# A twelve-stage decoder on one core: the combining step of the narrow attentions put into the Block of the stage that follows it, with the first part of that stage's norm interleaved

## The chip, the core and the metric

The kernel runs on one core of a Trainium2 chip. The core has a matrix engine (TensorE, PE in the rows; PEld is its loading of weights), a vector engine (VectorE, DVE), an engine for functions of one input (ScalarE, ACT), a general one (GpSimd, POOL) and one that here only issues transfers (SyncE, SP). Each has its own instruction stream, runs it in order, and waits for the others at semaphores. The metric is the device time of one launch in microseconds (us), lower is better. The kernel before took 1652.84 us in the median of three runs (1642.66 to 1654.35).

## The reference

The input `x` is 8 sequences of 256 tokens with 128 features, the context 8 sequences of 512 tokens. Four layers follow, each an attention, an attention over the context and a feed-forward step, all of the form `x = x + f(layernorm(x))`:

```
def _layernorm(x, axis=-1, eps=1e-05):
    m = jnp.mean(x, axis=axis, keepdims=True)
    v = jnp.var(x, axis=axis, keepdims=True)
    return (x - m) / jnp.sqrt(v + eps)
...
x = x + _L0_xattn_ref(_layernorm(x), ctx_1024, ...)      # 16 heads of 8, 512 keys
x = x + _L0_ffn_ref(_layernorm(x), ...)                  # 8 experts, 2 of them per token
...
x = x + _L2_xattn_ref(_layernorm(x), ctx_1024, ...)      # 16 heads of 8, 512 keys
x = x + _L2_ffn_ref(_layernorm(x), ...)                  # quantised gate, up and down
x = x + _L3_attn_ref(_layernorm(x), ...)                 # 16 heads of 8, causal, 256 keys
x = x + _L3_xattn_ref(_layernorm(x), ctx_1024, ..., mask, ...)   # causal, 256 keys, gated
x = x + _L3_ffn_ref(_layernorm(x), ...)                  # three low-rank blocks
```

The four attentions written out here are the narrow ones of the title. Each ends with `(sum of probs times v) / (sum of probs)`, in the last one times a sigmoid gate, then the product with the output matrix, its bias and the residual.

## The kernel before, in words

`x` lies transposed in `xT`, 128 features by 2048 tokens, in fp32, and is handled in four tiles of 512 tokens (`NT`). All scratch buffers of a stage are cut by a `Carver` out of one tensor `arena`, so stages share its space. PSUM has eight banks, `ps[:, 0..7, :]`, of 512 columns.

A stage is a `Block`: one function for each engine, whose instructions run in the written order. Waits and increments of named semaphores are written by hand (`g["added"].at(n)` is the n-th increment in this use). At the end of a Block all engines meet at a barrier, and the next Block's instructions start behind it. No planner and no scheduler decide the order.

A stage begins with a norm (class `Norm`, L209). For each tile: `mean` (L222), a PE product with a matrix of 1/128, into one bank; `centre` (L252) on DVE, `xT` minus that bank; `squares` (L241) on ACT; `variance` (L227), four PE products that give 128x1 columns; `deviation` (L246) on ACT; `invert` (L258) on DVE; `spread` (L232), four PE products; `scale` (L263) on DVE, which writes `xn`. `norm_pe` (L276) puts the four means first, then variances and spreads in turn. Helpers record some lines for several operations: L206 is the line of variance, of spread and of other small products, told apart by their operands (`mean_w,arena` is variance, `ident,small` is spread).

`narrow_attention` (L3261) runs a Block with the projections (`project`, L739, which has a norm and its own order of PE work) and the attention itself, and then calls `combine` (L1815), a Block of its own. There PE sums the denominators (L1838) and the numerators (L1847), ACT copies the numerators to SBUF (L1879), DVE inverts the denominators (L1900), PE spreads them (L1863), and then for each tile t: DVE multiplies (`quotient`, L1904), POOL multiplies by the gate where there is one (L1915), PE applies the output matrix (`out_proj`, L1872), and DVE adds bias and residual into `xT` (`add`, L1891). The names used below: q0 to q3 are the quotients, out0 to out3 the output products, add0 to add3 the residuals, mean0 to mean3 and c0 to c3 the means and centrings of the norm that follows.

There are four such places, numbered in order of time:

- place 1: the first attention over the context, then `experts` (L2411), whose norm is followed by eight-column products for the routing (`logits`);
- place 2: the third layer's attention over the context, then `quantised_ffn`, which also scales and rounds its weights (DVE L2998 to L3060, ACT L2947, POOL L3110) while the norm runs;
- place 3: the last causal attention, then the projections of the last attention over the context, which read `ctxT` from DRAM (SP L784);
- place 4: that gated attention, then `lora_ffn`, the last stage.

At each place the following stage's SP function issues the loads of its weights at the start of its Block. These lines are the end of a combine and the start of the norm behind it:

```
pe.matmul(ps[:, 6 + t % 2, :], w[:, W_O:W_O + P], out[:, t, :], ...).then_inc(g["out_proj"].sem, 1)
dve.scalar_tensor_tensor(xt, ps[:, 6 + t % 2, :], w[:, W_BO:W_BO + 1], xt, ALU.add, ALU.add)
pe.matmul(c.ps[:, self.mean_at[t], :], c.mean_w[:, :], self.tile(c.xT, t), ...)
dve.tensor_tensor(self.centred[:, t, :], self.tile(c.xT, t), c.ps[:, self.mean_at[t], :], ALU.subtract)
```

Of the kernel before, what the change touches and what calls it, by code (L numbers as in the profile page):

```python
# [29 lines left out]
P = 128  # L30
# [17 lines left out]
WARM_UP = 2  # L48
GROUPS = H // 4
# [159 lines left out]
class Norm:  # L209
# [3 lines left out]
    def __init__(self, c, cv, mean=(0, 1, 2, 3), var=(6, 7, 6, 7), spread=(0, 1, 2, 3), padded=None):  # L213
# [3 lines left out]
        self.mean_at, self.var_at, self.spread_at = mean, var, spread  # L217
# [34 lines left out]
    def centre(self, dve, t):  # L252
        c, g = self.c, self.c.sig
# [433 lines left out]
A_REST = A_V + (TC // P) * P  # L687
M_X, M_XT = 0, 2 * SC
# [42 lines left out]
class Program:  # L731

    def __init__(self, sync, tensor, scalar, vector, gpsimd, advance, parts=0, values=0):
        self.sync, self.tensor, self.scalar, self.vector, self.gpsimd = sync, tensor, scalar, vector, gpsimd
        self.advance, self.parts, self.values = advance, parts, values

def project(c, slot, name, nk, from_ctx, key_mask):  # L739
# [11 lines left out]
    norm = Norm(c, Carver(c, A_REST), var=(4, 4, 4, 4), spread=(2, 3, 2, 3))  # L751
# [204 lines left out]
    return Program(sync, tensor, scalar, vector, gpsimd, advance, len(units), nv)  # L956
# [858 lines left out]
def combine(c, slot, guard=False, gated=False):  # L1815
# [6 lines left out]
    cv = Carver(c, A_REST)  # L1822
    NTI = T // NT
    num, out, gate = cv.f32(NTI, NT), cv.f32(NTI, NT), cv.f32(NTI, NT)
    recip = cv.f32(S)
# [3 lines left out]
    with nc.Block() as block:  # L1829

        @block.tensor
        def _(pe):
            for h in range(2):
                for k in range(GROUPS):
                    for t in TS:
                        at = 28 - H * h - 4 * k
                        b = 2 * t + h
                        mm = pe.matmul(ps[32 * t:32 * t + 32, 0, 0:S], c.consts[:, C_DEN + at:C_DEN + at + 32],  # L1838
                                       summed[:, k, b * S:(b + 1) * S], start=(h + k == 0), stop=(h == 1 and k == GROUPS - 1),
                                       skip_group_check=True)  # L1840
            mm.then_inc(g["den"].sem, 1)
            for t in TS:
                if t >= 2:

                    pe.wait_ge(g["num_kept"].sem, g["num_kept"].at(t - 1))
                for k in range(GROUPS):
                    mm = pe.matmul(ps[32 * k:32 * k + 32, 1 + t % 2, :], c.consts[:, C_SUM:C_SUM + 32],  # L1847
                                   summed[:, k, t * NT:(t + 1) * NT], start=True, stop=True, skip_group_check=True)
                mm.then_inc(g["num"].sem, 1)
            if gated:  # L1850
                for t in TS:
                    if t < 2:
                        pe.wait_ge(g["num_kept"].sem, g["num_kept"].at(t + 3))
                    else:
                        pe.wait_ge(g["gate_out"].sem, g["gate_out"].at(t - 1))
                    pe.matmul(ps[:, 1 + t % 2, :], w[:, W_G:W_G + P], c.xn[:, t * NT:(t + 1) * NT], start=True, stop=True)\
                      .then_inc(g["gate_in"].sem, 1)

            pe.wait_ge(g["den_recip"].sem, g["den_recip"].at(1))
            for h in range(2):  # L1860
                for t in TS:
                    r = slice(32 * t, 32 * t + 32)
                    mm = pe.matmul(ps[:, SPREAD[t], h * S:(h + 1) * S], c.consts[r, C_HEAD + P * h:C_HEAD + P * h + P],  # L1863
                                   recip[r, :], start=True, stop=True, skip_group_check=True)
                    if h:
                        mm.then_inc(g["den_spread"].sem, 1)
            ready = g["divided" if gated else "quotient"]
            for t in TS:
                pe.wait_ge(ready.sem, ready.at(t + 1))
                if t >= 2:  # L1870
                    pe.wait_ge(g["residual"].sem, g["residual"].at(t - 1))
                pe.matmul(ps[:, 6 + t % 2, :], w[:, W_O:W_O + P], out[:, t, :], start=True, stop=True)\  # L1872
                  .then_inc(g["out_proj"].sem, 1)

        @block.scalar
        def _(act):
            for t in TS:
                act.wait_ge(g["num"].sem, g["num"].at(t + 1))
                act.activation(num[:, t, :], ps[:, 1 + t % 2, :], ACT.Identity).then_inc(g["num_kept"].sem, 1)  # L1879
            if gated:  # L1880
                for t in TS:
# [887 lines left out]
NL = 6  # L2769
# [699 lines left out]
```

## Time and profile before

| | |
|---|---|
| median of three runs | 1652.84 us (1642.66, 1652.84, 1654.35) |
| the profiled execution, device time | 1651.98 us |
| its span, first to last instruction | 1650.3 us |
| PE busy | 1457.7 us (88%) |
| DVE, ACT, POOL busy | 992.7, 804.4, 456.1 us |
| mean granted PE clock, 1 is full | 0.942 |

In a timeline row, consecutive like instructions are merged: the start is that of the first, the time is from the first's start to the last's end. In brackets stands how long the engine was idle just before, and what ended that.

### The profile page before, as it was taken

The numbers are of one execution on the slowest core, as the hardware profiler recorded it, in microseconds if no ns is written. First come the engines' busy times: TensorE is split into PE (matmuls) and PEld (weight loads), VectorE is DVE, ScalarE is ACT, GpSimd is POOL, SyncE is SP. The second block draws the span as 40 slices with busy tenths as digits, with TensorE's granted clock in tenths as the row PEclk, the third lists the DMA queues.
The fourth block names the chain that finished last, engine by engine and source line by source line (L and its number), as shares of the span: only waits on it lengthen the run. The fifth ranks groups of instructions, "written<-read, shape, count | busy, mean of one in ns | idle before, by whom it ended". The sixth has DMA issues, their size and how long they took to land. (4 is left out here: it accounts for less than half of the span.)

```text
span 1650.3 us, 30033 instructions
## 1 busy us (share of the span) xinstructions
PE 1457.7 (88%) x10730; PEld 736.4 (45%) x10730; DVE 992.7 (60%) x1940; ACT 804.4 (49%) x1498; POOL 456.1 (28%) x656
## 2 busy tenths in 40 slices
PE   7989899999999999788887898888869788878877
PEld 5767634444364444446643452222335233523344
DVE  5666488888153222465548578898285575557545
ACT  4455437677533333314440136777554466436636
POOL 7112210000004566320127230000022455235511
PEclk9999999999979999989997898999977899989988
DMA  2000362111020000001000163221001521252100
GB/s 100 1 0 0 125 199 84 45 44 29 7 111 1 0 0 1 0 7 45 12 7 0 52 197 116 71 53 35 4 29 44 178 68 30 83 170 65 31 1 26
DMA packets 82393, 85.45 MB, mean 52 GB/s; under 512 B 7244, under 2 KB 67916, under 8 KB 81772
## 3 DMA queue, kind: packets, MB, share of 16 engines
q1 hardware_dynamic: 82296, 84.18, 16.4%
q8 instruction: 57, 0.93, 0.2%
q14 instruction: 40, 0.33, 0.1%
HBM read 51.06 MB, written 32.51 MB: 51 GB/s over the span
## 5 line engine op out<-in xcount | busy, mean ns | idle before, releaser
L1284 ACT ACTIVATE arena<-ps 128x1024 f32<-128x1024 f32 x256 | 261.9, 1023 | 111.8 <-PE ps L1193 110.9
L1178 PE MATMUL ps<-k_stack,q_stack 49*128 49x512 bf16 x512 | 192.7, 387 | 15.1 <-DVE small L1307 12.9
L1193 PE MATMUL ps<-q_stack,k_stack 51*128 51x256 bf16 x1024 | 191.8, 275 | 0.5 <-ACT arena L1284 0.4
L1304 DVE CUSTOM_DVE_ANT_0 small<-ps,mask_b 128x512 bf16<-128x512 f32 x256 | 168.0, 689 | 29.6 <-PE ps L1178 28.0
L1307 DVE TENSOR_REDUCE small<-ps 128x1 f32<-128x512 f32 x256 | 162.3, 685 | 18.6 <-PE ps L1178 17.5
L1490 DVE TENSOR_REDUCE small<-ps 128x6 f32<-128x768 f32 x128 | 122.6, 958 | 74.9 <-PE ps L1373 72.7
L1205 PE MATMUL ps<-arena,v_pad 128*32 128x256 f32 x2048 | 163.4, 393 | 1.1 <-ACT arena L1284 1.1
L1467 ACT ACTIVATE arena<-ps 128x384 f32<-128x384 f32 x256 | 117.8, 488 | 75.8 <-PE ps L1392 75.0
L1083 POOL TENSOR_SCALAR_AFFINE_SELECT arena<-arena 128x256 f32<-128x256 f32 x256 | 101.9, 406 | 85.1 <-ACT arena L1467 84.6
L2633 POOL TENSOR_TENSOR arena<-arena 128x512 f32<-128x512 f32 x64 | 79.6, 1268 | 101.6 <-ACT arena L2527 101.6
L2559 DVE TENSOR_TENSOR arena<-ps,arena 128x512 f32<-128x512 f32 x64 | 44.3, 692 | 101.5 <-PE ps L2474 101.4
L1185 PE MATMUL ps<-mask_b,ident_b 64*128 64x512 bf16 x512 | 99.8, 383 | 0.5
L1055 POOL TENSOR_TENSOR small<-small 128x16 bf16<-128x16 f32 x64 | 13.8, 216 | 312.7 <-DVE small L1310 284.4
L1178 PEld LDWEIGHTS ps<-k_stack,q_stack 49*128 49x128 bf16 x512 | 47.8, 94 | 113.1 <-DVE small L1307 82.1
L1193 PEld LDWEIGHTS ps<-q_stack,k_stack 51*128 51x128 bf16 x1024 | 75.5, 95 | 29.3 <-issue 6.8
L2521 ACT ACTIVATE arena<-ps 128x512 f32<-128x512 f32 x64 | 38.2, 597 | 90.4 <-PE ps L2470 90.4
L947 POOL TENSOR_TENSOR arena<-arena 128x512 bf16<-128x512 f32 x40 | 45.5, 1157 | 117.4 <-ACT arena L856 117.4
L224 PE MATMUL ps<-xT,mean_w 128*128 128x512 f32 x96 | 51.1, 681 | 18.8 <-DMA xT<-in_xT 4.7
L2470 PE MATMUL ps<-xn,arena 128*128 128x512 f32 x128 | 66.8, 604 | 0.0
L2499 PE MATMUL ps<-arena 128*128 128x512 f32 x128 | 66.1, 602 | 0.7
L2474 PE MATMUL ps<-xn,arena 128*128 128x512 f32 x128 | 66.3, 600 | 0.0
L1205 PEld LDWEIGHTS ps<-arena,v_pad 128*32 128x32 f32 x2048 | 41.1, 108 | 56.2 <-issue 53.1
(357 smaller groups left out, 3002.8 us busy)
## 6 DMA issues: line engine op xcount, KB each, us to landing
q_stack<-q_scratch SPq DMA_DIRECT2D x128, 96.0 KB
k_stack<-k_scratch SPq DMA_DIRECT2D x64, 192.0 KB
k_scratch<-arena SPq DMA_DIRECT2D x8, 768.0 KB, 3.8
k_stack<-k_scratch SPq DMA_DIRECT2D x64, 96.0 KB
q_scratch<-arena SPq DMA_DIRECT2D x4, 1152.0 KB, 6.7
arena<-in_ctxT SPq DMA_DIRECT2D x8, 512.0 KB, 6.5
k_scratch<-arena SPq DMA_DIRECT2D x8, 512.0 KB, 4.7
k_scratch<-arena SPq DMA_DIRECT2D x16, 256.0 KB, 4.6
```

What stands on the lines that cost most here:

```text
L1083: pool.affine_select(diag, diag, [[0, 2], [1, P]], ALU.is_ge, 0.0, 0, -1).then_inc(g["masked"].sem, 1)
L1178: pe.matmul(ps[:, t, :], c.q_stack[par][64 * e:64 * e + ROW_MAX, pr, t * P:(t + 1) * P], c.k_stack[par][64 * e:64 * e + ROW_MAX, pr, :], s ...
L1185: return pe.matmul(ps[:, 2 + 2 * (i % 2) + half, :], c.ident_b[r, :], c.mask_b[r, m:m + 2 * S], start=first, stop=False, skip_group_check= ...
L1193: mm = pe.matmul(ps[:, bank, (ch % 2) * S:(ch % 2 + 1) * S], c.k_stack[prv][64 * e:64 * e + ROWS, pr, ch * P:(ch + 1) * P], c.q_stack[prv] ...
L1205: mm = pe.matmul(ps[32 * j:32 * j + 32, 6 + grp % 2, 0:S], c.v_pad[par][:, piece, head_of(i), :], buf.probs[i % 8][:, piece * S:(piece + 1 ...
L1284: act.activation(buf.probs[i % 8], ps[:, bank:bank + 2, :].rearrange("p a n -> p (a n)"), ACT.Exp, scale=scale).then_inc(g["probs"].sem, 1)
L1304: dve.tensor_tensor_reduce(buf.junk[t], ps[:, t, :], c.mask_b[:, M_X + t * SC:M_X + (t + 1) * SC], 1.0, FLOOR, op0=ALU.add, op1=ALU.max, a ...
L1307: dve.tensor_reduce(out, ps[:, t, :], X, ALU.max).then_inc(g["maxed"].sem, 1)
L1467: act.activation(buf.probs[i % 8][:, 0:3 * P], ps[:, 4 + i % 2, 0:3 * P], ACT.Exp, scale=scale)\
L1490: dve.tensor_reduce(buf.m3[par][:, hf, :, pr % HALF, :], ps[:, bank:bank + 2, 0:3 * P].rearrange("p e (a n) -> p e a n", a=3), X, ALU.max)\
L2470: pe.matmul(ps[:, 2 + u % 2, :], w13[:, (ex * 4 + j) * P:(ex * 4 + j + 1) * P], x, start=True, stop=True)\
L2633: pool.tensor_tensor(slot(v), slot(v), share_e[v // 2 % 2], ALU.mult).then_inc(g["act_made"].sem, 1)
```

## The change

`combine` no longer opens a Block. It and the stages that follow return a `Program`, a function for each engine, and `combine_into` runs the combine's functions and then the follower's in one Block. SP has only the follower's function, so its loads are issued at the start of the combine. The follower's `Norm` is told `begun=True`: its own `mean` and `centre` do nothing, and the combine issues them, each mean on PE behind an output product, each centring on DVE behind a residual. The means go to banks 3, 2, 1, 0. `combine` counts its residuals with `added` instead of `residual`. Its buffers move: `num`, `out` and `recip` to the space of the attention's values (`A_V`), `gate` behind the place of the norm's buffers; `experts` and `quantised_ffn` put the buffers that are loaded early behind `A_REST + S`. Two waits are new outside the combine: at place 3 SP waits for the last numerators before it loads the context, and in `experts` POOL waits for the last residual before it clears `shareT`.

```
+AFTER_COMBINE = (3, 2, 1, 0)
...
     def mean(self, pe, t):
+        if not self.begun:
+            self.begin_mean(pe, t)
+
+    def begin_mean(self, pe, t):
         c, g = self.c, self.c.sig
         pe.matmul(c.ps[:, self.mean_at[t], :], c.mean_w[:, :], self.tile(c.xT, t), start=True, stop=True)\
...
     def centre(self, dve, t):
+        if not self.begun:
+            self.begin_centre(dve, t)
...
         if from_ctx:
             src = c.io["ctxT"].rearrange("p (b s) -> p b s", b=B)
+            if begun:
+                sp.wait_ge(g["num"].sem, g["num"].at(NTI))
...
-def combine(c, slot, guard=False, gated=False):
+def combine(c, slot, norm, guard=False, gated=False):
...
-    cv = Carver(c, A_REST)
-    num, out, gate = cv.f32(NTI, NT), cv.f32(NTI, NT), cv.f32(NTI, NT)
-    recip = cv.f32(S)
+    cv = Carver(c, A_V)
+    num, out, recip = cv.f32(NTI, NT), cv.f32(NTI, NT), cv.f32(S)
+    gate = Carver(c, A_GATE).f32(NTI, NT)
...
-    with nc.Block() as block:
+    def begin_mean(pe, t):
+        pe.wait_ge(g["added"].sem, g["added"].at(t + 1))
+        if t == 1:
+            last = g["gate_out" if gated else "num_kept"]
+            pe.wait_ge(last.sem, last.at(NTI))
+        norm.begin_mean(pe, t)
...
             for t in TS:
                 pe.wait_ge(ready.sem, ready.at(t + 1))
-                if t >= 2:
-                    pe.wait_ge(g["residual"].sem, g["residual"].at(t - 1))
                 pe.matmul(ps[:, 6 + t % 2, :], w[:, W_O:W_O + P], out[:, t, :], start=True, stop=True)\
                   .then_inc(g["out_proj"].sem, 1)
+                if t:
+                    begin_mean(pe, t - 1)
+            begin_mean(pe, NTI - 1)
...
                 if t:
                     add(t - 1)
+                if t > 1:
+                    norm.begin_centre(dve, t - 2)
             add(NTI - 1)
+            norm.begin_centre(dve, NTI - 2)
+            norm.begin_centre(dve, NTI - 1)
...
+        pool.wait_ge(g["added"].sem, g["added"].at(NTI))
         pool.memset(shareT, 0.0).then_inc(g["made"].sem, 1)
...
+def combine_into(c, slot, follow, **how):
+    end = combine(c, slot, follow.norm, **how)
+    def tensor(pe):
+        end.tensor(pe)
+        follow.tensor(pe)
...
+    run(c, Program(follow.sync, tensor, scalar, vector, gpsimd, advance))
...
-        narrow_attention(c, 0, "w_l0x", ctx_keys=SC, mask="given")
-        experts(c)
+        run(c, narrow_attention(c, 0, "w_l0x", ctx_keys=SC, mask="given"))
+        combine_into(c, 0, experts(c))
...
-        narrow_attention(c, 0, "w_l2x", ctx_keys=SC)
-        quantised_ffn(c)
-        narrow_attention(c, 1, "w_l3a")
-        narrow_attention(c, 0, "w_l3x", ctx_keys=S, key_mask=True, guard=True, gated=True)
-        lora_ffn(c)
+        run(c, narrow_attention(c, 0, "w_l2x", ctx_keys=SC))
+        combine_into(c, 0, quantised_ffn(c))
+        run(c, narrow_attention(c, 1, "w_l3a"))
+        combine_into(c, 1, narrow_attention(c, 0, "w_l3x", ctx_keys=S, key_mask=True, begun=True))
+        combine_into(c, 0, lora_ffn(c), guard=True, gated=True)
```

The order of PE's instructions at place 1, before. `att_w` is the output matrix (an out), `xT,mean_w` a mean, `mean_w,arena` a variance, `ident,small` a spread; the branches are the end of one Block and the start of the next:

```order
L1863 MATMUL ps<-arena,consts 128x256 x7
L1872 MATMUL ps<-arena,att_w 128x512 [waits quotient] x2
L1872 MATMUL ps<-arena,att_w 128x512 [waits residual,quotient] x2
L1829 UNCONDITIONAL_BRANCH
L2452 UNCONDITIONAL_BRANCH [waits barrier_Pool_Activation_PE_DVE_SP_release]
L224 MATMUL ps<-xT,mean_w 128x512 x4
L206 MATMUL ps<-mean_w,arena 128x1 [waits ln_square]
```

And in the changed kernel:

```order
L1879 MATMUL ps<-arena,consts 128x256 x7
L1886 MATMUL ps<-arena,att_w 128x512 [waits quotient] x2
L230 MATMUL ps<-xT,mean_w 128x512 [waits added]
L1886 MATMUL ps<-arena,att_w 128x512 [waits quotient]
L230 MATMUL ps<-xT,mean_w 128x512 [waits num_kept,added]
L1886 MATMUL ps<-arena,att_w 128x512 [waits quotient]
L230 MATMUL ps<-xT,mean_w 128x512 [waits added] x2
L207 MATMUL ps<-mean_w,arena 128x1 [waits ln_square]
```

Mean0 now stands between out1 and out2 and mean1 between out2 and out3, each with a wait for a residual; the barrier is gone. PE's order at the other three places moved alike, at place 4 with `divided` for `quotient` and `gate_out` for `num_kept`.

DVE's order at place 1, before (`arena<-ps,arena` is a quotient, `xT<-ps,att_w,xT` a residual, `arena<-xT,ps` a centring):

```order
L1904 TENSOR_TENSOR arena<-ps,arena 128x512 [waits den_spread,num_kept] x2
L1891 SCALAR_TENSOR_TENSOR xT<-ps,att_w,xT 128x512 [waits out_proj]
L1904 TENSOR_TENSOR arena<-ps,arena 128x512 [waits den_spread,num_kept]
L1891 SCALAR_TENSOR_TENSOR xT<-ps,att_w,xT 128x512 [waits out_proj]
L1904 TENSOR_TENSOR arena<-ps,arena 128x512 [waits den_spread,num_kept]
L1891 SCALAR_TENSOR_TENSOR xT<-ps,att_w,xT 128x512 [waits out_proj] x2
L1829 UNCONDITIONAL_BRANCH
L2540 UNCONDITIONAL_BRANCH [waits barrier_Pool_Activation_PE_DVE_SP_release]
L255 TENSOR_TENSOR arena<-xT,ps 128x512 [waits ln_mean] x3
L261 RECIPROCAL small<-small 128x4 [waits ln_std]
```

And in the changed kernel:

```order
L1919 TENSOR_TENSOR arena<-ps,arena 128x512 [waits den_spread,num_kept] x2
L1906 SCALAR_TENSOR_TENSOR xT<-ps,att_w,xT 128x512 [waits out_proj]
L1919 TENSOR_TENSOR arena<-ps,arena 128x512 [waits den_spread,num_kept]
L1906 SCALAR_TENSOR_TENSOR xT<-ps,att_w,xT 128x512 [waits out_proj]
L265 TENSOR_TENSOR arena<-xT,ps 128x512 [waits ln_mean]
L1919 TENSOR_TENSOR arena<-ps,arena 128x512 [waits den_spread,num_kept]
L1906 SCALAR_TENSOR_TENSOR xT<-ps,att_w,xT 128x512 [waits out_proj]
L265 TENSOR_TENSOR arena<-xT,ps 128x512 [waits ln_mean]
L1906 SCALAR_TENSOR_TENSOR xT<-ps,att_w,xT 128x512 [waits out_proj]
L265 TENSOR_TENSOR arena<-xT,ps 128x512 [waits ln_mean] x2
L271 RECIPROCAL small<-small 128x4 [waits ln_std] x2
```

c0 now stands ahead of q3 and c1 ahead of add3, each with a wait for its mean.

## Rows read from the trace of the kernel before

**Rows 1.** The page: engines' busy times, and PE's granted clock in 40 slices.

```profile
PE 1457.7 (88%) x10730; PEld 736.4 (45%) x10730; DVE 992.7 (60%) x1940; ACT 804.4 (49%) x1498; POOL 456.1 (28%) x656
PEclk9999999999979999989997898999977899989988
```

**Rows 2.** Timeline (start, length, engine, line, idle before) of place 1, 445 to 457.

```profile
445.16 1.29 DVE L1904 TENSOR_TENSOR arena<-ps,arena 128x512 f32<-128x512 f32 x2 [2.84 <-PE ps L1863]
445.91 1.98 PE L1872 MATMUL ps<-arena,att_w 128*128 128x512 f32 x4 [0.84 <-DVE arena L1904]
...
447.07 0.75 DVE L1891 SCALAR_TENSOR_TENSOR xT<-ps,att_w,xT 128x512 f32<-128x512 f32 x1 [0.62 <-PE ps L1872]
447.74 0.68 DVE L1904 TENSOR_TENSOR arena<-ps,arena 128x512 f32<-128x512 f32 x1
448.33 0.74 DVE L1891 SCALAR_TENSOR_TENSOR xT<-ps,att_w,xT 128x512 f32<-128x512 f32 x1
...
450.89 0.75 DVE L1891 SCALAR_TENSOR_TENSOR xT<-ps,att_w,xT 128x512 f32<-128x512 f32 x1 [0.51 <-PE ps L1872]
...
451.97 3.67 PE L224 MATMUL ps<-xT,mean_w 128*128 128x512 f32 x8 [1.11 <-PEq L1829]
...
453.10 0.69 DVE L255 TENSOR_TENSOR arena<-xT,ps 128x512 f32<-128x512 f32 x1 [1.46 <-PE ps L224]
...
455.48 1.84 PE L206 MATMUL ps<-mean_w,arena 128*128 128x1 f32 x16
```

**Rows 3.** Timeline of place 2, 1188 to 1204: DVE and ACT.

```profile
1188.27 1.29 DVE L1904 TENSOR_TENSOR arena<-ps,arena 128x512 f32<-128x512 f32 x2 [2.83 <-PE ps L1863]
...
1195.08 0.29 DVE L2804 TENSOR_TENSOR arena<-ident,mean_w 128x128 f32<-128x128 f32 x1 [0.32 <-PEq L1829]
...
1198.88 0.55 DVE L2998 TENSOR_REDUCE small<-arena 128x3 f32<-128x384 f32 x1 [0.26 <-DMA arena<-in_clips]
...
1202.08 0.20 DVE L3060 RECIPROCAL small<-small 128x7 f32<-128x7 f32 x1
...
1202.41 1.25 ACT L2947 ACTIVATE arena<-arena,consts,small 128x128 f32<-128x128 f32 x3
```

**Rows 4.** Timeline of place 3, 1411 to 1423: quotients, means, context loads, projections.

```profile
1411.24 1.29 DVE L1904 TENSOR_TENSOR arena<-ps,arena 128x512 f32<-128x512 f32 x2 [2.84 <-PE ps L1863]
...
1418.43 1.96 SPq L784 DMA_DIRECT2D arena<-in_ctxT  x4
...
1421.56 0.95 PE L206 MATMUL ps<-mean_w,arena 128*128 128x1 f32 x8
...
1422.37 1.10 PE L815 MATMUL ps<-arena,att_w 128*128 128x512 f32 x2
```

**Rows 5.** Timeline of place 4, 1577 to 1595: gate products, outs, means, first variance.

```profile
1577.16 1.29 DVE L1904 TENSOR_TENSOR arena<-ps,arena 128x512 f32<-128x512 f32 x2 [7.08 <-PE ps L1863]
...
1579.26 3.50 PE L1872 MATMUL ps<-arena,att_w 128*128 128x512 f32 x4 [2.18 <-POOL arena L1915]
...
1584.11 1.13 PE L1872 MATMUL ps<-arena,att_w 128*128 128x512 f32 x2 [1.36 <-POOL arena L1915]
1584.22 1.26 POOL L1915 TENSOR_TENSOR arena<-arena 128x512 f32<-128x512 f32 x1 [0.16 <-DVE arena L1904]
...
1588.54 5.67 PE L224 MATMUL ps<-xT,mean_w 128*128 128x512 f32 x8 [1.11 <-PEq L1829]
...
1594.05 1.84 PE L206 MATMUL ps<-mean_w,arena 128*128 128x1 f32 x16
```

**Rows 6.** Windows: stretch and length, PE busy, granted clock, DMA share, GB/s.

```profile
452.00:458.90 6.90, 6.90 (x40) 1.00 0.81 305
458.90:472.40 13.50, 13.50 (x67) 0.52 0.49 201
1195.10:1206.00 10.90, 10.79 (x72) 1.00 0.42 118
1585.30:1592.10 6.80, 5.46 (x7) 0.53 0.00 0
```

More of the change, by code:

```diff
@@ L750, in project @@
     vt = fold(c.arena[:, A_V:A_REST], (TC // P, P))
[L751 removed]
+    norm = Norm(c, Carver(c, A_REST), var=(4, 4, 4, 4), spread=(2, 3, 2, 3), begun=begun)
     TS = range(T // NT)
@@ L2424, in experts @@
     share_e = [cv.f32(NT) for _ in range(2)]
+    shareT = cv.bf16(T)
+    lg, e, sc, masked, rank = (cv.f32(TT, NE) for _ in range(5))
+    assert cv.at <= A_REST + S
+    cv.at = A_REST + S
     w = cv.f32(NE + 4 * NE * P + 2 * NE * P)
@@ L2431, in experts @@
     share_rest = cv.f32(TT, NE)
-    shareT = cv.bf16(T)
-    lg, e, sc, masked, rank = (cv.f32(TT, NE) for _ in range(5))
     gmax, grank, chosen = (cv.f32(TT, 4) for _ in range(3))
@@ new lines, in scalar, with silu, keep_share @@
+    def scalar(act):
+        def silu(u):
+            act.wait_ge(g["gate"].sem, g["gate"].at(u + 1))
+            if u >= RING_UNITS:
+                act.wait_ge(g["down"].sem, g["down"].at(u - RING_UNITS + 1))
+            act.activation(slot(u), ps[:, 2 + u % 2, :], ACT.Silu).then_inc(g["silu"].sem, 1)
+        def keep_share(p):
+            act.wait_ge(g["share_in"].sem, g["share_in"].at(p + 1))
+            if p >= 2:
+                act.wait_ge(g["act_made"].sem, g["act_made"].at(2 * p - 2))
+            act.activation(share_e[p % 2], ps[:, p % 2, :], ACT.Identity).then_inc(g["share_out"].sem, 1)
+        norm_act(norm, act)
+        act.activation(c.small[:, NT:NT + 1], c.consts[:, C_EPS:C_EPS + 1], ACT.Exp)
+        act.wait_ge(g["maxed"].sem, g["maxed"].at(1))
+        act.activation(e, lg, ACT.Exp).then_inc(g["probs"].sem, 1)
+        for u in range(N + LAG):
+            v = u - LAG
+            if u < N:
+                silu(u)
+            if v >= -SPREAD_LEAD and (v + SPREAD_LEAD) % 2 == 0 and v + SPREAD_LEAD < N:
+                keep_share((v + SPREAD_LEAD) // 2)
@@ L3117, in quantised_ffn, with sync @@
-    norm.advance()
-    lora.advance()
-    g.advance(quant_chain=made[0], weights_in=32, w_scaled=1, w_rounded=3, made=3, w_quant=3, turned=3, weights_kept=2, w_down_kept=1,
-              clip_sig=1, x_max=3, max_turned=2, scaled=2, rounded=NTI + N, lifted=NTI + N, quantised=NTI + (U - 1) * NTI,
-              gate=N, up=N, silu=N, gated=N, h_max=NTI + 1, h_topped=NTI, down=NTI, residual=NTI)
+    def sync(sp):
+        sp.dma_start(w, c.io["w_quant"]).then_inc(g["weights_in"].sem, 16)
+        sp.dma_start(clip, c.io["clips"]).then_inc(g["weights_in"].sem, 16)
+        lora.load(sp)
@@ new lines, in advance @@
+    def advance():
+        norm.advance()
+        lora.advance()
+        g.advance(quant_chain=made[0], weights_in=32, w_scaled=1, w_rounded=3, made=3, w_quant=3, turned=3, weights_kept=2, w_down_kept=1,
+                  clip_sig=1, x_max=3, max_turned=2, scaled=2, rounded=NTI + N, lifted=NTI + N, quantised=NTI + (U - 1) * NTI,
+                  gate=N, up=N, silu=N, gated=N, h_max=NTI + 1, h_topped=NTI, down=NTI, residual=NTI)
+    return Program(sync, tensor, scalar, vector, gpsimd, advance, norm=norm)
```

1150 lines of the change are left out of this document (569 added, 581 removed).

## The prediction, made before the changed kernel was timed

> **What bounds the kernel now.** I read the page first: PE is busy for 1457.7 of 1650.3 us, no other engine above 992.7, and its clock is full but for some slices [rows 1]. A share of 88% says little about four short places, so I went to the timeline of each. There the reader is to see a chain that runs through PE and DVE in turn and then through PE alone. At place 1 DVE and PE pass quotients, out products and residuals to each other; the last residual, add3, starts at 450.89 and ends at 451.64; behind the barrier the means start at 451.97, PE having been idle for 1.11 us; four means take 3.67 us, and the first variance starts at 455.48 [rows 2]. From there on PE has no gap: 6.90 of 6.90 us busy up to 458.90 and 13.50 of 13.50 after it [rows 6]. So what such a place costs is told by one instant, the start of the first variance (var0). All that I forecast is how much earlier var0 comes, and whether what follows lets that pass.
>
> **Steps taken from the rows.** A matmul that waits for DVE starts 0.75 us after the start of a quotient (445.16 to 445.91) and so about 0.83 after that of a residual, which is 0.07 longer; DVE starts 1.16 us after the start of the out product that it waits for (445.91 to 447.07) and 1.13 after that of a mean (451.97 to 453.10); DVE starts its next instruction 0.67 us after the last (447.07 to 447.74); a fp32 matmul holds PE for 0.86 us, since four with their drain take 3.67 [rows 2].
>
> **Place 1, step by step.** add0 starts at 447.07 as before, so mean0 starts at 447.90, which is behind out1. Out2 was ready to start at 448.49 (q2 at 447.74), and now waits for mean0: 448.76. add1 starts at 448.33 as before, c0 at 447.90 + 1.13 = 449.03. c0 stands ahead of q3, which moves to 449.69. add2 follows at 450.35, c1 at 451.01 (mean1 behind out2 at 449.62 is ready before). Out3 starts behind q3 at 450.48, add3 at 451.67, 0.8 us later than before. Mean3 waits for it: 452.50. var0 follows at 453.36. It was at 455.48, so **2.1 us** are gained. Three of the four means, 2.6 us of PE, and the barrier lie now beside the DVE work; the price is the 0.8 us by which add3 is late. What is late next is the variance itself: squares need c0 and c1, done at 449.7 and 451.7, so ACT is in time. The second variance ends before DVE has to have inverted the first, so the spreads move by the same 2.1 us.
>
> **Place 3** has the same order and the same distances: q0 at 1411.24 is 966.08 after that of place 1, so var0 would come at 1419.44 instead of 1421.56, **2.1 us** [rows 2, 4]. The context loads, before issued at 1418.43 and not waited for by the first projection at 1422.37 (its row shows no idle time), are issued behind the numerators, ahead of 1411.24, and have more time than before. The new wait on SP holds only these loads and the later stores, which wait for the projections anyway.
>
> **Place 2** has more on DVE: 0.29 for `lora.centre`, which moves from ahead of c0 to behind c3, and the first weight maximum, 0.55 at 1198.88, which before waited 0.26 for a load and now does not, as the loads start with the combine [rows 3]. q0 starts at 1188.27, so var0 comes 8.20 later at 1196.5, c3 ends at about 1197.4, `lora.centre` and the maximum end at 1198.2, and only then DVE inverts. The first spread therefore gains 1.8, not 2.1. The weight scales at 1202.08 gain about 2.0; ACT rounds weights at 1202.41 behind the third deviation, which hangs on that spread, and POOL's rounding follows it. I take **1.8 us**.
>
> **Place 4** is ruled by POOL's gate products. Quotients start at 1577.16, out0 at 1579.26, out2 at 1584.11 after 1.36 us in which PE stood idle, the means at 1588.54 in 5.67 us, var0 at 1594.05 [rows 5]. Mean0 fits the idle time ahead of out2. c0 moves q3 by 0.65, so POOL's last product goes from 1584.22 to about 1584.9 and out3 to about 1586.2. From 1585.30 to 1592.10 the clock was 0.53 [rows 6]. If it is as low again, out3, mean2 and mean3 take 1.7 us each and var0 comes at 1591.5, a gain of 2.5; with the full clock var0 comes at 1589.0, a gain of 5.0. PE stood idle ahead of that fall and the change fills part of the gap, but out0 and out1 run before it as they did, so neither end is nearer: I take the middle, **3.8 us**, and keep both ends.
>
> **What costs nothing.** The loads that now run beside the combine: beside the norm of place 1 the DMA share was 0.81 [rows 6], and the centring there took 0.69, a quotient without any loads 0.68 [rows 2], so transfers do not slow these engines. The table load for the square root, a part of the norm's ACT work, now stands behind the copies of the numerators, where ACT has nothing to do until c0. POOL clears `shareT` behind add3, hidden by the rest of the norm, as DVE asks for it only after the last `scale`. The moved buffers alter no instruction.
>
> **The sum.** 2.1 + 1.8 + 2.1 + 3.8 = 9.8 us. The profiled execution took 1651.98 us, its span and 1.68 around it; 1651.98 - 9.8 = 1642.2, rounded to **1642**. The profiled execution lies 0.9 below the median of the runs shown, and they differ by 11.7 among themselves, more than the forecast gain.
>
> **Rivals.** First, *the clock stays up in the norm of place 1*. There it fell at 458.90, and PE worked for 13.50 us at 0.52 [rows 6]; at the full clock the same work takes 7.0, so 6.5 us more would be gained: 1635.5. For it: the change takes out PE's idle 1.11 us ahead of the means. Against it: place 2 had the same gap and its norm ran at 1.00 [rows 6], and at place 1 PE had been busy without a gap from 451.97 on when the clock fell. The Trainium skill, "TensorE: Matmul & The Clock Gate", section "Why this matters for your kernels", advises against long idle gaps between bursts of matmuls, because they bring the half clock back. By that rule the changed kernel, with fewer gaps, would keep the clock here and come to 1635.5; the trace agrees with it at place 4, where idle time stands ahead of the fall, and not at place 1, where none does.
>
> Second, on the other side, *norms that now run at the full clock fall to the half one*. Place 1 shows that this stretch of 128x1 variances and small products can be at 0.52 although PE never pauses; which norm is hit may hang on small shifts in time, and the change shifts each of them. Its place is the norms of places 2, 3 and 4, its price that of place 1, 6.5 us each. One more such norm leaves 1642.2 + 6.5 = 1648.7, a gain still; from two on the kernel is slower: 1655.2, and 1661.7 with three. For it: the clock left its upper level in many slices of the page [rows 1]. Against it: of four norms only one was hit in full.
>
> Third, *the change does not do what it says at the end*: var0 comes earlier, but what follows waits for something that has not moved, such as POOL's rounding at place 2 or a store and reload of the projections at place 3, or mean0 and c0 delay the quotients by more than the steps above. Then only a part arrives, say places 1 and 4 at their lower ends, 2.1 + 2.5: 1647.4. Against it: PE has no gap behind var0 at place 1, and the projections at place 3 are made in one PE order.
>
> **Chances.** Forecast 0.62, clock stays up 0.14, clock falls elsewhere 0.12, only a part 0.12. The range reaches to the first rival with some of the spread of the runs below it, and above to the third with the same spread and a part of the second: 1633 to 1652. A change of 1% is about what a measurement of this kernel can tell from none; 1% of the median is 16.5 us, so faster by more than that needs 1636.3, which most of the first rival and a small tail of the forecast reach: 0.14. Slower by more than 1% needs 1669.4, all norms hit and more: 0.03. Within 1%: 0.83.
>
> **What would show it.** In the profile after, at place 1: mean0 between out1 and out2, add3 0.5 to 1.1 us later after q0 than now (5.73), and var0 8.2 us after q0 (now 10.3); at place 3 the same; at place 2 the weight scales 11.8 after its q0 (now 13.8); at place 4 var0 11.9 to 14.4 after q0 (now 16.9). Wrong would be: a wait of out2 or q3 of over 1 us for a mean, PE waiting for a load or for POOL where it did not, or the four distances as forecast and a span that has not followed; then the clock outside these places decides, and the windows of the norms would show it.

## The result and the profile after

The changed kernel took 1641.41 us in the median of 20 runs (1634.69 to 1651.49), the kernel before, run beside it, 1651.33 (1637.06 to 1657.12, 20 runs). The ratio is 0.9951, 95% interval 0.9931 to 0.9971: a gain of 8.1 us (4.8 to 11.4) on 1651.33, and 9.9 between the medians. The forecast was 1642.

The page of the changed kernel, busy times and granted clock, against [rows 1]:

```profile
span 1640.0 us, 29985 instructions
PE 1457.5 (89%) x10730; PEld 733.2 (45%) x10730; DVE 992.8 (61%) x1940; ACT 804.8 (49%) x1498; POOL 456.3 (28%) x656
PEclk9999999999989999989997898999977799989898
```

PE is busy for 1457.5 us, before 1457.7, with 10730 products both times: no work has gone, only idle time. Place 1 in the timeline of the changed kernel (start, length, engine, line, idle before), against [rows 2]:

```profile
444.88 1.29 DVE L1919 TENSOR_TENSOR arena<-ps,arena 128x512 f32<-128x512 f32 x2 [2.85 <-PE ps L1879]
...
446.79 0.75 DVE L1906 SCALAR_TENSOR_TENSOR xT<-ps,att_w,xT 128x512 f32<-128x512 f32 x1 [0.62 <-PE ps L1886]
...
447.60 1.12 PE L230 MATMUL ps<-xT,mean_w 128*128 128x512 f32 x2
...
448.56 1.02 PE L1886 MATMUL ps<-arena,att_w 128*128 128x512 f32 x2
448.76 0.69 DVE L265 TENSOR_TENSOR arena<-xT,ps 128x512 f32<-128x512 f32 x1
449.36 0.69 DVE L1919 TENSOR_TENSOR arena<-ps,arena 128x512 f32<-128x512 f32 x1
...
451.13 2.13 PE L230 MATMUL ps<-xT,mean_w 128*128 128x512 f32 x4
...
451.33 0.75 DVE L1906 SCALAR_TENSOR_TENSOR xT<-ps,att_w,xT 128x512 f32<-128x512 f32 x1
...
453.10 1.84 PE L207 MATMUL ps<-mean_w,arena 128*128 128x1 f32 x16
```

Mean0 stands ahead of out2, c0 ahead of q3, and only mean2 and mean3 (2.13 us) remain behind out3. PE's idle 1.11 us is gone. Add3 starts 6.45 us after q0 (444.88 to 451.33), 0.72 later than before, and var0 8.22 after it (453.10), before 10.32.

The same distance at place 2, with DVE's part of that norm, against [rows 3]:

```profile
1188.99 0.69 DVE L265 TENSOR_TENSOR arena<-xT,ps 128x512 f32<-128x512 f32 x1 [0.42 <-PE ps L230]
1189.59 0.28 DVE L2824 TENSOR_TENSOR arena<-ident,mean_w 128x128 f32<-128x128 f32 x1
1189.79 0.55 DVE L3013 TENSOR_REDUCE small<-arena 128x3 f32<-128x384 f32 x1
1190.26 0.17 DVE L271 RECIPROCAL small<-small 128x4 f32<-128x4 f32 x1
...
1192.28 0.20 DVE L3075 RECIPROCAL small<-small 128x7 f32<-128x7 f32 x1
```

q0 starts there at 1180.56: the weight scales come 11.72 after it (before 13.81), and the maximum no longer waits for a load. Places 3 and 4 on PE, against [rows 4, 5]; q0 starts at 1401.86 and 1571.77:

```profile
1410.08 0.95 PE L207 MATMUL ps<-mean_w,arena 128*128 128x1 f32 x8
1410.89 1.10 PE L828 MATMUL ps<-arena,att_w 128*128 128x512 f32 x2
...
1573.86 3.03 PE L1886 MATMUL ps<-arena,att_w 128*128 128x512 f32 x4 [2.18 <-POOL arena L1933]
1576.68 1.91 PE L230 MATMUL ps<-xT,mean_w 128*128 128x512 f32 x2
1578.38 1.23 PE L1886 MATMUL ps<-arena,att_w 128*128 128x512 f32 x2
1579.45 1.02 PE L230 MATMUL ps<-xT,mean_w 128*128 128x512 f32 x2
1581.31 1.12 PE L1886 MATMUL ps<-arena,att_w 128*128 128x512 f32 x2 [0.84 <-POOL arena L1933]
1582.28 2.13 PE L230 MATMUL ps<-xT,mean_w 128*128 128x512 f32 x4
1584.25 1.84 PE L207 MATMUL ps<-mean_w,arena 128*128 128x1 f32 x16
```

Var0 comes 8.22 and 12.48 us after q0, before 10.32 and 16.89. The four gains are 2.10, 2.09 (weight scales), 2.10 and 4.41, in sum 10.7, which lies in the interval of the ratio. The windows of the changed kernel (stretch and length, PE busy, clock, DMA share, GB/s) show the norm of place 1, its slow part, the two sides of the instant at which the clock fell there, the norm of place 2, and place 4 from q0 to var0, against [rows 6]:

```profile
453.10:467.10 14.00, 13.70 (x89) 0.72 0.00 1
458.91:468.88 9.97, 9.97 (x50) 0.52 0.01 2
453.10:459.20 6.10, 5.80 (x52) 1.00 0.00 0
459.25:460.25 1.00, 1.00 (x7) 0.50 0.06 16
1188.79:1198.79 10.00, 7.65 (x68) 1.00 0.01 2
1571.77:1584.25 12.48, 9.46 (x17) 0.86 0.00 0
```

The clock still falls in the norm of place 1, at about 459.2, while PE is busy: its only gap there is one of 0.30 us, which ends 1.2 us ahead of the fall, and before there was none.

### The profile page after: what moved, and what is told of

Same layout as the page of the kernel before. It is cut to its first block and busy times, and to the rows that moved or that the text cites. A ratio compares the mean times of both kernels' runs of the same rounds, so it can differ in the third digit from the quotient of the medians.

```text
span 1640.0 us, 29985 instructions
## 1 busy us (share of the span) xinstructions
PE 1457.5 (89%) x10730; PEld 733.2 (45%) x10730; DVE 992.8 (61%) x1940; ACT 804.8 (49%) x1498; POOL 456.3 (28%) x656
## 5 line engine op out<-in xcount | busy, mean ns | idle before, releaser
L1206 PE MATMUL ps<-q_stack,k_stack 51*128 51x256 bf16 x1024 | 191.3, 275 | 0.6 <-ACT arena L1297 0.4
L1403 PE MATMUL ps<-q_stack,k_stack 51*128 51x256 bf16 x256 | 64.9, 292 | 1.0 <-DMA q_stack<-max_rows 0.5
```

The costliest lines, as they stand in the source:

```text
L1206: mm = pe.matmul(ps[:, bank, (ch % 2) * S:(ch % 2 + 1) * S], c.k_stack[prv][64 * e:64 * e + ROWS, pr, ch * P:(ch + 1) * P], c.q_stack[prv] ...
```

## The experiments

The distances of all profiles, in us from q0 of the place: var0 at places 1 to 3; the first large product of the experts at place 1 ("gate"); ACT's first rounding of weights at place 2; the first projection at place 3; var0 at place 4. Then the clock in the 14 us behind var0 of place 1 and in the 10 us behind that of place 2.

| kernel | var0 1-3 | gate, 1 | rounding, 2 | projection, 3 | var0, 4 | clock 1 | clock 2 |
|---|---|---|---|---|---|---|---|
| before | 10.32 | 27.18 | 14.14 | 11.13 | 16.89 | 0.64 | 1.00 |
| before_again | 10.32 | 27.18 | 14.14 | 11.13 | 17.04 | 0.64 | 0.68 |
| changed | 8.22 | 24.00 | 12.06 | 9.03 | 12.48 | 0.72 | 1.00 |
| after_again | 8.23 | 23.86 | 12.23 | 9.03 | 12.11 | 0.72 | 0.67 |
| e1_no_interleave | 8.96 | 23.36 | 12.80 | 9.77 | 13.47 | 0.80 | 1.00 |
| e2_late_loads | 8.23 | 23.90 | 15.57 | 11.28 | 12.60 | 0.72 | 0.65 |
| e3_q3_first | 8.22 | 25.52 | 12.35 | 9.04 | 11.30 | 0.62 | 0.66 |
| e4_fill_norm1 | 8.22 | 21.33 | 12.06 | 9.03 | 10.96 | 1.00 | 0.98 |
| e34_both | 8.22 | 21.33 | 12.41 | 9.03 | 11.37 | 1.00 | 0.66 |
| e6_fill_1_and_2 | 8.22 | 21.34 | 12.74 | 9.04 | 10.66 | 1.00 | 1.00 |
| e5_two_blocks | 11.47 | 31.97 | 18.66 | 13.83 | 15.89 | 0.50 | 0.50 |
| e7_two_blocks_filled | 12.46 | 26.89 | 16.28 | 13.94 | 16.55 | 0.80 | 1.00 |

**Theory and rivals.** The theory: the gain is the four local distances, made of the barrier that goes, the interleaving, and loads that start early enough; what else differs between two executions is PE's clock. The rivals: the interleaving alone gains; the loads do not matter; the change has moved something between the places.

### One Block without the interleaving

```
+                if t >= 2:
+                    pe.wait_ge(g["added"].sem, g["added"].at(t - 1))
...
-                if t:
-                    begin_mean(pe, t - 1)
-            begin_mean(pe, NTI - 1)
+            for t in TS:
+                begin_mean(pe, t)
```

and on DVE all centrings behind add3.

> One Block as in the changed kernel, but all means stand behind out3 and all centrings behind add3, as before the change, so only the barrier and the loads' start are different from before. Distances from q0 to the first variance: before 10.32 us at places 1 to 3 and 16.89 at place 4, in the changed kernel 8.22 and 12.48. Theory (the barrier's idle PE is the larger part, the interleaving the smaller one): add3 back at 5.73 after q0; PE starts the means right behind out3 instead of 1.11 us behind its own idle stretch, and var0 comes 8.8 to 9.1 after q0 at places 1 to 3, so 1.2 to 1.5 of the 2.1 us are kept; at place 4 12.9 (full clock) to 15.7 (half clock). Kernel 5 to 8 us faster than before. Rival (the interleaving is what gains, the barrier hardly anything): var0 about 10 after q0 at places 1 to 3, kernel 1 to 3 us faster than before.

Measured: 1646.51 us, before beside it 1652.29, ratio 0.9949 (0.9923 to 0.9976). Var0 comes 8.96 after q0 at places 1 to 3 and 13.47 at place 4. So 1.36 of the 2.10 us come with the one Block, in which PE no longer idles at a barrier, and 0.74 with the interleaving on top of it; the rival expected about 10. In the time of the whole kernel the interleaving does not show: 0.9949 here, 0.9951 with it. At place 1 these 0.74 us did not reach the experts: the clock fell later here than in the changed kernel (0.80 against 0.72), and the first large product came 0.64 earlier (23.36 against 24.00).

### The loads as late as before

In `experts`, `quantised_ffn` and `project`, ahead of the follower's first load:

```
     def sync(sp):
+        sp.wait_ge(g["added"].sem, g["added"].at(NTI))
```

> The changed kernel, but SP waits for the last residual before it issues the follower's loads at places 1 to 3, so that they start about as late as before. Theory (the early start of the loads is a condition of the gain at places 2 and 3): place 1 keeps var0 at 8.2 us after q0; at place 2 the weight maximum on DVE waits for its load until about 11 after q0 and the weight scales come 13.8 to 14.3 after q0 (changed kernel 11.72, before 13.81), though var0 stays at 8.2; at place 3 the first projection comes at 11 after q0 (changed kernel 9.03, before 11.13). The kernel is 3 to 5 us slower than the changed one. Rival (the loads were early enough before and only the norm's own order gains): scales at 11.7, projection at 9.0 and no difference in time to the changed kernel.

Measured: 1649.82 us, ratio 0.9989 (0.9950 to 1.0029), so the gain cannot be told from none. Var0 stays at 8.23 at places 1 to 3 (12.60 at place 4). Place 2 on DVE and PE, place 3 on PE, from the timeline of this kernel:

```profile
1193.65 0.55 DVE L3015 TENSOR_REDUCE small<-arena 128x3 f32<-128x384 f32 x1 [1.79 <-DMA arena<-in_clips]
1194.12 0.23 DVE L271 RECIPROCAL small<-small 128x4 f32<-128x4 f32 x2
...
1194.35 2.07 PE L207 MATMUL ps<-ident,small 128*128 128x128 f32 x8 [1.73 <-DVE small L271]
...
1413.86 1.10 PE L828 MATMUL ps<-arena,att_w 128*128 128x512 f32 x2 [2.11 <-DMA arena<-in_ctxT]
```

The norm's inversion is queued on DVE behind a maximum that waits 1.79 us for its load, so PE stands idle for 1.73 us ahead of the spreads, which then take 2.07 us, in the changed kernel 1.15. The weight scales came at 12.94, earlier than expected, but the rounding on ACT, which stands behind the third deviation and so behind slow variances, at 15.57; at about the same clock and with early loads it came at 12.23. At place 3 the whole gain goes (11.28 against 9.03). The early loads are a condition of two of the four terms. At place 1 the combine ran with a DMA share of 0.65 in the changed kernel and 0.00 here, with the same 8.22 and 8.23: transfers beside it cost nothing there.

### q3 ahead of c0

```
-                if t:
+                if t and t < NTI - 1:
                     add(t - 1)
-                if t > 1:
-                    norm.begin_centre(dve, t - 2)
+            norm.begin_centre(dve, 0)
+            add(NTI - 2)
+            norm.begin_centre(dve, 1)
             add(NTI - 1)
             norm.begin_centre(dve, NTI - 2)
```

> The changed kernel with another order on DVE: q3 ahead of c0 and c0 ahead of add2. Theory (at places 1 to 3 PE's own chain out2, mean1, out3 and add3 sets var0; at place 4 POOL's last gate product, which waits for q3 behind c0): places 1 to 3 keep 8.2 us from q0 to var0 within 0.4; at place 4 POOL's last product starts 2.3 us earlier, out3 follows it, and var0 comes 0.7 to 2.2 us earlier than 12.48 after q0. Rival (POOL is no longer what place 4 waits for): 12.4 to 12.6 there.

Measured: 1641.21 us, ratio 0.9927 (0.9891 to 0.9963), not to be told from the changed kernel. Places 1 to 3 keep 8.22, and place 4 gains 1.2 (11.30). POOL's last product starts there 6.84 after q0 instead of 8.22, 1.4 earlier and not 2.3. So c0 ahead of q3 costs 1.2 us at place 4 while the clock is partly low, as in both of these executions (0.86 and 0.85); at the full clock it is 0.3 (10.96 and 10.66 in the table, the runs e4 and e6). At place 1 the clock fell earlier (0.62), and the experts' first product came 1.5 later than in the changed kernel, more than place 4 gained in that execution.

### Products that hold the clock at place 1

```
         norm.variance(pe, t)
+        if fill:
+            keep_clock(norm.c, pe, 2, bank=fill)
...
             follow(t - 2)
+            if fill:
+                keep_clock(norm.c, pe, 2, bank=fill)
...
-        norm_pe(norm, pe, follow=logits)
+        norm_pe(norm, pe, follow=logits, fill=5)
```

> The changed kernel with work added whose result nobody reads: two bf16 products of 128x512 on PE behind each variance and each routing product in the norm of place 1, 16 to 18 in all. Theory (in that norm PE is busy with 128x1 and 128x8 products, and these do not hold the clock): the granted clock, which was about 0.5 from 459 to 468 us, stays near 1, the norm is done 3 to 6 us earlier, and the fillers cost 2 to 4 of it; kernel 0 to 5 us faster than the changed one. Rival (the clock falls there for another reason, such as the load of the stage before): clock still about 0.5 in that norm and the kernel 3 to 6 us slower.

Measured: 1636.84 us (4 runs), ratio 0.9893 (0.9843 to 0.9944), an interval that overlaps that of the changed kernel. The products are 12, not 16 to 18: two behind each variance and behind the first two of the four routing products. The norm of place 1 and the stretch from q0 to var0 of place 4, in the windows of this kernel:

```profile
458.23:472.23 14.00, 13.85 (x109) 1.00 0.01 1
...
1562.48:1573.44 10.96, 8.02 (x16) 1.00 0.00 0
```

The clock holds, though PE has more to do: the experts' first product starts 21.33 after q0, in the changed kernel 24.00. Place 4, whose code is that of the changed kernel, had the full clock in this execution and needed 10.96. Its timeline from q0 (1562.48) on:

```profile
1564.58 2.34 PE L1890 MATMUL ps<-arena,att_w 128*128 128x512 f32 x4 [2.19 <-POOL arena L1937]
...
1569.19 1.27 POOL L1937 TENSOR_TENSOR arena<-arena 128x512 f32<-128x512 f32 x1 [0.75 <-DVE arena L1923]
...
1570.51 1.12 PE L1890 MATMUL ps<-arena,att_w 128*128 128x512 f32 x2
```

Out0 and out1 take 2.34 us, POOL's last product starts 6.71 after q0, and out3 follows at 8.03, 0.05 us behind the end of that product: POOL's chain and PE's own end almost together here.

### Both edits, and the two kernels again

The first of these runs has the two diffs above together, the other two have none.

> The changed kernel with q3 ahead of c0 on DVE and with the extra bf16 products on PE in the norm of place 1, that is, the two edits tried one by one before. Theory: the clock holds in the norm of place 1 and the first large product of the experts starts 13.1 us after the first variance (changed kernel 15.8), followed by products at the full clock, together some 4.7 us less; at place 4 var0 comes 10.9 (full clock) to 11.3 us after q0 (changed kernel 12.48 at a mixed clock). Kernel 4 to 7 us faster than the changed one, some 13 to 17 faster than before. Rival (the time gained in one norm comes back as a lower clock later): the distances as given, and a median within 2 us of the changed kernel's.

> The changed kernel again. If the part of the time that the distances do not explain is the clock of PE, which is not the same from execution to execution, then the distances at places 1 to 3 repeat to 0.02 us (8.22; weight scales 11.72; first projection 9.03), place 4 lies between 10.9 and 12.6, and the instants of q0 at places 2 to 4 move by several us against the first profile, with the clock of the stretches between. If the change itself moved something between the places, these instants repeat with the distances.

> The kernel before again, for a second profile. If the distance at place 4 hangs on the clock in the stretch of the out products and the means (0.53 in the first profile), var0 comes there anywhere between 14.0 (full clock) and 16.9 us after q0, and the gain of the change at place 4 is 1.5 to 6 us from execution to execution; places 1 to 3 repeat 10.32 to 0.02. Otherwise place 4 repeats 16.89 too.

Measured side by side on one chip: both edits 1634.89 us (6 runs, 1627.83 to 1640.80), ratio 0.9907 (0.9876 to 0.9938); the changed kernel 1638.86 (12 runs), ratio 0.9947 (0.9919 to 0.9975); before 1649.36. The version with both edits is the fastest by its median, 4.0 us below the changed kernel and 14.5 below before; the two intervals overlap a little, so only its gain against before is settled, and between theory and rival these runs do not decide.

The changed kernel repeated the distances of var0 at places 1 to 3 to 0.01 us, and the weight scales at 11.72, while q0 of places 2, 3 and 4 stood 3.0 us later, 1.1 earlier and 6.3 earlier than in its first profile. So what lies between the places differs from execution to execution of one kernel. The windows behind var0 of place 2 in the two executions of one kernel are `1.00` in the rows of the result, and this from the second:

```profile
1191.83:1201.83 10.00, 10.00 (x63) 0.67 0.01 2
```

The kernel before had 1.00 and 0.68 in the same place, and there the first turn of the weights on PE came 18.3 and 20.6 us after q0. So a norm that falls to the half clock in one execution and not in the next costs 2.3 us there, as much as a term of the sum, and it is not the change that does it. At place 4 I had thought that the kernel before might show another distance in a second execution. It repeated: 17.04 against 16.89, with a clock of 0.70 both times.

### Interleaved, but in two Blocks

```
+    def idle(eng):
+        pass
-    run(c, Program(follow.sync, tensor, scalar, vector, gpsimd, advance))
+    run(c, Program(idle, end.tensor, end.scalar, end.vector, end.gpsimd, lambda: None))
+    run(c, Program(follow.sync, follow.tensor, follow.scalar, follow.vector, follow.gpsimd, advance))
```

> Means and centrings interleaved as in the changed kernel, but the combine and its follower in two Blocks again, so the barrier stands between c3 and the squares, and the loads start behind it as before the change. Theory (the two halves of the change need each other): ACT's first square cannot start before the barrier, which opens about 9.4 us after q0; var0 follows its end, at 10.1 to 10.4 after q0 at place 1, where before it came at 10.32, so nothing is gained there; at place 2 the weight scales come at 13.5 to 16 (before 13.81), at place 3 the first projection at 11.0 to 12 (before 11.13); kernel within 3 us of before. Rival (the interleaving gains by itself): var0 at 9.4 or earlier at place 1, kernel 2 to 4 us faster than before.

Measured: 1673.7 us, ratio 1.0154 (1.0120 to 1.0187), 25 us slower than before by the ratio. Theory and rival both missed that. Place 1 in the timeline of this kernel:

```profile
457.59 1.28 ACT L245 ACT_TABLE_LOAD   x1 [9.90 <-PEq L3308]
...
458.99 1.13 ACT L250 ACTIVATE arena<-arena 128x512 f32<-128x512 f32 x2
459.66 3.58 PE L207 MATMUL ps<-mean_w,arena 128*128 128x1 f32 x16 [3.08 <-ACT arena L250]
```

I had left out the table load, 1.28 us ahead of ACT's first square, so var0 comes 11.47 after q0 and not 10.1 to 10.4. That is 1.15 us at a place, and no 25. The rest stands in the length of the variances: two of them take 3.58 us, in the changed kernel 1.84. PE had stood idle for 3.08 us at all four places. At places 1 to 3 the clock fell within this idle time, and PE came back at the half one; at place 4 it fell 1.2 us behind var0. The first two rows are PE's idle time at place 2 (1203.65 to 1206.73), the next two the start of the norm at place 4, the last four the norms:

```profile
1203.65:1206.20 2.55, 0.00 (x1) 1.00 0.19 45
1206.25:1206.73 0.48, 0.00 (x0) 0.50 0.97 355
1611.25:1612.40 1.15, 1.15 (x11) 1.00 0.00 0
1612.42:1613.42 1.00, 1.00 (x6) 0.50 0.00 0
459.66:473.66 14.00, 14.00 (x66) 0.50 0.79 326
1206.73:1216.73 10.00, 10.00 (x47) 0.50 0.34 98
1431.85:1441.85 10.00, 9.50 (x47) 0.68 0.37 129
1611.25:1623.25 12.00, 12.00 (x61) 0.55 0.00 0
```

From var0 to the end of the norm or its projections, PE took 20.5, 13.5, 21.3 and 15.5 us here, and 16.9, 8.0, 17.8 and 9.8 before: 18.4 us more in sum. Var0's own distances add 1.15 three times and take 1.0 at place 4, which makes 20.9 us; the interval of the ratio is 19.8 to 30.8.

### The same with PE kept busy

```
+    def tensor(pe):
+        keep_clock(c, pe, 14, bank=5)
+        follow.tensor(pe)
-    run(c, Program(follow.sync, follow.tensor, follow.scalar, ...
+    run(c, Program(follow.sync, tensor, follow.scalar, ...
```

> The kernel with two Blocks and interleaved means (24 us slower than before), with 14 bf16 products of 128x512, whose result nobody reads, on PE at the start of each follower, some 3.0 us that fill the 3.08 us in which PE waited there for ACT's first square. Nothing else differs. Theory (the norms fell to the half clock because PE had stood idle ahead of them): var0 stays 11.4 to 11.7 after q0, the first two variances take 1.84 us again instead of 3.58, the norms of places 1 to 4 run above 0.8, and the kernel is 10 to 20 us faster than without the products, 1654 to 1664. Rival (the clock falls with the barrier or the late loads, whatever PE does): norms at about 0.5 again, 1671 to 1676.

Measured: 1657.9 us, ratio 1.0056 (1.0034 to 1.0079). Place 1 on PE, and the windows of the four norms:

```profile
455.91 3.18 PE L186 MATMUL ps<-mask_b,ident_b 128*128 128x512 bf16 x14 [1.05 <-PEq L3308]
458.93 1.84 PE L207 MATMUL ps<-mean_w,arena 128*128 128x1 f32 x16
...
458.93:472.93 14.00, 13.56 (x95) 0.80 0.74 309
1199.48:1209.48 10.00, 7.64 (x68) 1.00 0.24 68
1425.65:1435.65 10.00, 9.46 (x65) 1.00 0.26 88
1600.82:1612.82 12.00, 11.86 (x90) 0.86 0.01 1
```

The products start only when the barrier opens and hold var0 back to 12.46, 1.0 us later than without them and later than I expected, at three places; and yet the kernel is 15.8 us faster by the medians, which come from two chips, and 16 by the ratios to before, because the norms keep the clock longer. So the cause is not the barrier and not the late loads, which are the same in both, but what PE does in the wait. The products do two things, they fill the idle time and put large products ahead of the small ones. At places 1 to 3 the clock had fallen while PE stood idle, before any small product; at place 4 these runs do not tell the two apart. The Trainium skill, "TensorE: Matmul & The Clock Gate", section "Why this matters for your kernels", advises against long idle gaps between bursts of matmuls; these two runs agree with it at places 1 to 3: var0 at the half clock behind an idle 3.08 us, and at the full one where 14 products stood in between.

### Products at place 2 too

On top of both edits, in `quantised_ffn`:

```
-        norm_pe(norm, pe)
+        norm_pe(norm, pe, fill=5)
```

> The fastest kernel so far (q3 ahead of c0, extra products in the norm of place 1) with two such products behind each variance in the norm of place 2 too, 8 in all, 1.7 us of PE. That norm ran at 1.00 in some executions and at about 0.67 in others. Theory (these products hold the clock there, and PE has 2.35 us idle in that norm at the full clock to take them): the clock of the 10 us behind var0 is above 0.9, the weights are turned when they are in the executions with the full clock, and the median is 0 to 3 us below that of the fastest kernel. Rival (what follows place 2 decides the clock again, or the products come into the way): the median is level or up to 3 us above.

Measured: 1636.08 us (6 runs), ratio 0.9914 (0.9885 to 0.9943), level with both edits alone (0.9907). The clock holds (1.00), as the theory said. The rounding came at 12.74, later than without products at either clock (12.06 and 12.41). PE's first turn of the weights, which comes later, started 16.9 us after q0: 2.1 earlier than with both edits alone, whose clock was low there (19.0), and 0.7 later than in the changed kernel at the full clock (16.2). So the products cost 0.7 us there and save 2.1 where the clock would have fallen; the time of the whole kernel shows no gain, as the rival said.

## Why the prediction was right, and where it was not

- **What a place costs is told by var0.** Right at places 3 and 4 and nearly at 2. At place 1 it told only part: q0 to the experts' first product became 3.2 us shorter (27.18 to 24.00), not 2.1. The norm behind var0 became 1.1 shorter too, since the clock fell 6.1 us after var0 (453.10 to 459.2) instead of 3.9 (455.48 to 459.3; the prediction read the fall 0.4 us early, at 458.90). The step from "From there on PE has no gap" to "what such a place costs is told by one instant" left out that the clock changes the length of what follows.
- **Places 1 and 3, 2.1 us each.** Measured 2.10 and 2.10, the starts of place 1 within 0.11 us of the working (counted from q0); add3 0.72 late where 0.8 was worked out.
- **Place 2, 1.8 us.** Too small: the weight scales gained 2.09 and the rounding 2.08. The step that failed added up the lengths of rows. `lora.centre` at 1189.59 is followed by the maximum after 0.20 us and by the inversion after 0.67, not after 0.29 and 0.84: the rows of DVE overlap. So the inversion was in time, and the spread lost nothing.
- **Place 4, 3.8 us, between 2.5 and 5.0.** Measured 4.41 and, in the second profile, 4.8 (16.89 to 12.11). That this is near the middle is partly luck, since the clock was low at another point than taken. The prediction asked whether out3, mean2 and mean3 would run at the half clock. They ran at the full one (1.12 and 2.13 us); the clock was low from 1575.4 to 1578.8, over out1 and mean0, so out3 came 9.54 us after q0 and not 9.0, and of the 5.0 at the full clock only 0.6 was lost. The upper end was too low as well: at the full clock the same order needs 10.96 (the run with products at place 1), a gain of 5.9. I had taken q3's place from a row in which out0 and out1 already ran slowly, 3.50 us [rows 5]; with the full clock they take 2.34, and out3 comes 8.0 us after q0 where I had 9.0. The lower end was not reached: from q0 to var0 the clock was 0.85 to 1.00 in every execution with the one Block and the interleaving, against 0.70 in both of the kernel before. So a part of the 4.41 is clock and not order: the four means took 5.67 us there before [rows 5], and 3.67 at place 1 [rows 2].
- **What costs nothing.** Right for the loads, shown by the run with late loads. The table load started at 444.39, 0.5 us ahead of q0, and nothing waited for it; with two Blocks it stood in the way of the first square.
- **First rival, the clock stays up at place 1.** It did not, with the gap gone. Behind the means PE had no gap before the fall in the kernel before, and one of 0.30 us in the changed one; what held the clock were larger products between the small ones. The advice on long idle gaps in the Trainium skill, "TensorE: Matmul & The Clock Gate", section "Why this matters for your kernels", fits the two Blocks and not this fall; here the measurement decides.
- **Second rival, norms fall to the half clock.** Not by this change, but the mechanism is real. Place 2's norm was at 1.00 or at 0.67 in executions of either kernel; and the interleaving without the one Block brings it at all four places, at 3.5 to 5.7 us a norm instead of the 6.5 priced from place 1.
- **Third rival, only a part arrives.** Not so; the run with late loads shows what would have brought it about.
- **The sum.** 9.8 forecast, 10.7 by the distances of the profile and 9.9 by the medians. That the medians agree so closely with 1642 is partly luck: two terms were too small, place 1 passed on 3.2 and not 2.1, and what lies between the places moves by more than a term. In the two first profiles the stretch from var0 of place 1 to q0 of place 2 became 5.3 us shorter (1.1 of it in the norm) and that from var0 of place 3 to q0 of place 4 6.1 longer, which nearly cancel; in the second profile of the changed kernel the latter was only 0.9 longer. The measurement told more than the 1% that the prediction granted it: the interval of the ratio is 0.4% wide.

Open: why the clock falls in the norm of place 1 where it does, and in some executions at place 2, with PE busy; no run here tells what sets the moment. Nor was it tried what holds the clock low at place 4 of the kernel before.

## What to carry to other kernels

Read a hand-over from stage to stage by the distance between two instants that every execution repeats (here q0 to var0 at places 1 to 3, to 0.02 us), not by the span, which moved by up to 20 us. Putting the start of the next stage in front of a barrier helped here only with everything that it waits for in front as well: ACT's squares, the table load and the loads; without that, PE's idle time at the barrier grew from 1.11 to 3.08 us and cost the clock of the stage behind it. Where a stretch of small products runs at the half clock, try a few large ones in between before reordering anything: at place 1 they gained 2.7 us locally, at place 2 nothing that the time of the kernel shows.

## What was not expected of the hardware

- An idle PE cost far more than its idle time: with 3.08 us at each of four places, 2 us more than before, the norms behind them took 18.4 us more, and the kernel became 25 us slower; 14 products at each place, whose result nobody reads, gave back some 16.
- PE without a gap is not PE at the full clock: 9.97 of 9.97 us busy with products of 128x1, 128x128 and 128x8 ran at 0.52. With 12 bf16 products of 128x512 added, the norm ran at 1.00 and ended 2.7 us sooner.
- The clock of one and the same norm (place 2) was 1.00 in one execution and 0.67 in the next, in both kernels.
